# Causal attention: the mask added by VectorE during the row maximum instead of by TensorE products

## The diff under test

TensorE writes the bare scores. VectorE runs one `tensor_tensor_reduce` for each head and row tile: it adds the scores and the mask, times -1, writes the result to `probs` in SBUF as float32, and keeps the minimum, which is the negated maximum. ScalarE then exponentiates `probs` in place with scale -1. The mask gets a block of zeros ahead of it, so that one operand covers both row tiles. TensorE's scores of a later pair now wait for these minima and not for the exponentials, and VectorE waits until the pair that used the same part of `probs` has been transposed.

```diff
-        maskb = at("maskb", 207.3125, [P, P], BF16)
+        maskb = at("maskb", 207.3125, [P, 2, P], BF16)
...
 def exps(b, p):
-                act.wait_ge(negmax_ready, b * (2 * PAIRS) + 2 * p + 2)
+                act.wait_ge(negmax_ready, 4 * (b * PAIRS + p + 1))
...
-                            probs[:, p % 4 // 2, k, lo:hi], ps[:, k, lo:hi], ACT.Exp, bias=negmax[:, o:o + 1],
+                            probs[:, p % 4 // 2, k, lo:hi], probs[:, p % 4 // 2, k, lo:hi], ACT.Exp, scale=-1.0, bias=negmax[:, o:o + 1],
                             accum_out=rowsum[:, t * HEADS + head:t * HEADS + head + 1])
...
 def maxima(b, p):
                 dve.wait_ge(scores_ready, b * PAIRS + p + 1)
-                for t in range(TB):
-                    lo, hi = (0, P) if t == 0 else (P, 3 * P)
-                    nc.vector.reduce_max(negmax.rearrange("p (u g t) -> p u g t", g=2, t=TB)[:, p % 4, :, t],
-                                         ps[:, k0:k1, lo:hi], axis=AX.X, negate=True).then_inc(negmax_ready, 1)
+                if not isinstance(b, int) or b * HEADS + 2 * p > 6:
+
+                    dve.wait_ge(pT_ready, b * HEADS + 2 * p - 6)
+                dve.sem_inc(dve_waited, 1)
+                for k in range(k0, k1):
+                    for t in range(TB):
+                        lo, hi = (0, P) if t == 0 else (P, 3 * P)
+                        o = p % 4 * 4 + (k - k0) * 2 + t
+                        nc.vector.tensor_tensor_reduce(
+                            probs[:, p % 4 // 2, k, lo:hi], ps[:, k, lo:hi],
+                            maskb[:, 1 - t:2, :].rearrange("p x n -> p (x n)"), -1.0, NO_MINIMUM, ALU.add, ALU.min,
+                            negmax[:, o:o + 1]).then_inc(negmax_ready, 1)
...
 def score(b, p, w):
-                    pe.wait_ge(probs_ready, b * PAIRS + p - 1)
+                    pe.wait_ge(negmax_ready, 4 * (b * PAIRS + p - 1))
...
-                        nc.tensor.matmul(ps[:, g, lo:hi], qkT[rows, hg, 0, t * P:(t + 1) * P],
-                                         qkT[rows, hg, 1, 0:(t + 1) * P], start=t == 1, stop=False)
-
-                for g in range(k0, k1):
-                    last = nc.tensor.matmul(ps[:, g, 0:4 * P].rearrange("p (x n) -> p x n", x=2)[:, :, 0:P],
-                                            identb[:, :], maskb[:, :].unsqueeze(1).to_broadcast([P, 2, P]),
-                                            start=False, stop=True)
+                        last = nc.tensor.matmul(ps[:, g, lo:hi], qkT[rows, hg, 0, t * P:(t + 1) * P],
+                                                qkT[rows, hg, 1, 0:(t + 1) * P], start=True, stop=True)
                 last.then_inc(scores_ready, 1)
```

More of the change, by code:

```diff
@@ L19 @@
 MASKED = -9.0e15
+NO_MINIMUM = 3.0e38
 FH, FI = 32, 8
@@ L521, in _ @@
             nc.gpsimd.tensor_copy(identb[:, :], ident[:, :]).then_inc(consts_ready, 1)
-            nc.gpsimd.tensor_copy(maskb[:, :], mask[:, :]).then_inc(consts_ready, 1)
+            nc.gpsimd.memset(maskb[:, 0, :], 0.0).then_inc(consts_ready, 1)
+            nc.gpsimd.tensor_copy(maskb[:, 1, :], mask[:, :]).then_inc(consts_ready, 1)
             def root1(j):
@@ L1091, in _ @@
             round_weights(0)
-            dve.wait_ge(consts_ready, 2)
+            dve.wait_ge(consts_ready, 3)
             dve.wait_ge(xinv_ready, 1)
@@ L1568, in _ @@
         def _(pe):
-            pe.wait_ge(consts_ready, 2)
+            pe.wait_ge(consts_ready, 3)
             def total(k, w):
```

## The computation

```python
qkv = _bitlinear(x, w_qkv).reshape(B, N, 3, H, D)
q, k, v = (qkv[:, :, 0], qkv[:, :, 1], qkv[:, :, 2])
attn = jnp.einsum('bnhd,bmhd->bhnm', q, k) * SCALE
causal = jnp.tril(jnp.ones((N, N), dtype=bool))
attn = jnp.where(causal, attn, NEG)          # NEG = -9e15
attn = jax.nn.softmax(attn, axis=-1)
out = jnp.einsum('bhnm,bmhd->bnhd', attn, v).reshape(B, N, C)
return _bitlinear(out, w_proj)
```

## Where the time went without the edit

| what | value |
| --- | --- |
| median of 3 runs | 794.25 us (789.71 to 795.81) |
| the profiled execution's own time | 797.04 us |
| its span | 795.4 us |
| busy in the span: TensorE, VectorE, ScalarE, GpSimd | 88%, 69%, 50%, 48% |
| chain that ended last: TensorE, VectorE, ScalarE | 63%, 17%, 6% |
| attention, about 60 to 300 us | granted clock 1.00 from 60 to 290 us |

### Its profile

One profiled execution on the slowest core, in us unless ns is written; L12 is line 12 of the kernel. 1 busy time (PEld: TensorE's weight loads), 2 busy tenths in 40 slices (PEclk: granted clock), 3 DMA queues, 4 the chain that ended last, 5 costly groups with the idle time before them and its releaser, 6 DMA issues.

```text
span 795.4 us, 13862 instructions
## 1 busy us (share of the span) xinstructions
PE 701.4 (88%) x4418; PEld 498.4 (63%) x4418; DVE 551.4 (69%) x944; ACT 401.4 (50%) x1075; POOL 381.4 (48%) x325
## 2 busy tenths in 40 slices
PE   1699999999999995499999999999679997999991
PEld 0476766676776672377777777777568883555430
DVE  4456776768677575968989989988758463555275
ACT  4767787777778773212222222222536760565433
POOL 0000031130303215679999999999324552454433
PEclk9879999999999998599999999999899988999986
DMA  9899999999940002115642322424029213444283
GB/s 344 341 300 273 259 160 158 151 146 152 149 73 0 0 2 77 43 52 104 129 119 59 98 80 60 118 59 118 23 42 219 67 60 93 140 134 127 96 260 133
DMA packets 64293, 99.81 MB, mean 125 GB/s; under 512 B 3776, under 2 KB 36544, under 8 KB 63744
## 3 DMA queue, kind: packets, MB, share of 16 engines
q1 hardware_dynamic: 45440, 64.85, 35.3%
q0 software_dynamic: 18816, 34.50, 16.8%
HBM read 91.94 MB, written 50.45 MB: 179 GB/s over the span
## 4 chain that ended last, share of the span: by engine, by line
PE 63%; DVE 17%; ACT 6%; issue 5%; POOL 4%; DMA 3%; SPq 2%; DVEq 0%; POOLq 0%; ACTq 0%
PE ps L1801 21%; PE ps L1992 5%; PE ps L1639 5%; PE ps L1872 4%; PE ps L1653 4%; PE ps L1666 4%; PE ps L1805 3%; PE ps L1608 3%; POOL kv L587 2%; DVE small L1018 2%; PE ps L1845 2%; PE ps L1695 2%; PE ps L1643 2%; PE ps L1617 2%; PE ps L2033 2%
## 5 line engine op out<-in xcount | busy, mean ns | idle before, releaser
L1801 PE MATMUL ps<-kvh,toep 128*128 128x512 f32 x576 | 187.6, 407 | 7.4 <-DVE kvl L1279 7.4
L869 ACT ACTIVATE kvh<-kv 128x1024 fp32r<-128x1024 f32 x64 | 54.1, 847 | 172.0 <-POOL kv L587 172.0
L1801 PEld LDWEIGHTS ps<-kvh,toep 128*128 128x128 f32 x576 | 108.0, 190 | 45.8 <-DVE kvl L1279 11.4
L587 POOL TENSOR_TENSOR kv<-x1T,ctxT 128x1024 f32 (+1 forms) x64 | 125.4, 1978 | 6.6 <-issue 6.4
L1801 PE MATMUL ps<-kvl,toep 128*128 128x512 f32 x288 | 113.5, 394 | 0.0
L1114 DVE TENSOR_REDUCE small<-ps 128x2 f32<-128x256 f32 (+1 forms) x128 | 65.3, 552 | 65.3 <-PE ps L1643 65.2
L761 ACT ACTIVATE probs<-ps,small 128x128 f32<-128x128 f32 (+1 forms) x256 | 105.0, 440 | 3.8 <-DVE small L1114 2.4
L527 POOL TENSOR_TENSOR small<-small 128x2 f32<-128x2 f32 x7 | 4.9, 703 | 206.7 <-DVE small L1162 206.7
L1287 DVE TENSOR_TENSOR prod<-ps,ctxT 128x2048 f32<-128x2048 f32 x32 | 73.3, 2292 | 22.7 <-PE ps L1805 22.7
L769 ACT ACTIVATE probsT<-ps 128x384 f32<-128x384 f32 x128 | 56.2, 493 | 48.4 <-PE ps L1653 47.6
L1297 DVE TENSOR_REDUCE red<-prod 128x256 f32<-128x2048 f32 x32 | 73.2, 2286 | 2.3
(11 more groups left out here) (206 smaller groups left out, 1300.4 us busy)
## 6 DMA issues: line engine op xcount, KB each, us to landing
slot_dram<-kpad SPq DMA_DIRECT2D x1, 17476.0 KB, 144.1
toep_dram<-k_dram SPq DMA_DIRECT2D x1, 16384.0 KB, 69.4
toep<-toep_dram POOLq DMA_DIRECT2D x16, 1024.0 KB, 5.8
w<-w_t POOLq DMA_DIRECT2D x3, 2048.0 KB, 15.1
slot_x<-slot_dram SPq DMA_DIRECT2D x39, 128.5 KB, 2.1
ctxT<-ctx_t SPq DMA_DIRECT2D x1, 4096.0 KB, 29.8
yg<-y_dram SPq DMA_DIRECT2D x16, 256.0 KB, 3.4
out<-orow SPq DMA_DIRECT2D x16, 256.0 KB, 2.0
```

The lines of the kernel that those rows point to most:

```text
L587: nc.gpsimd.tensor_tensor(kv[:, s, mc:mc + 2, :].rearrange("p c (b j i) -> p (c b) j i", b=B, i=FI), over_i(filter_cols(x1T, h)[:, rows, : ...
L1801: last = nc.tensor.matmul(bank(s * C + lc), toep[:, q, hh % 2, part, block_], moving[:, s, mc, :], start=mc == 0 and n == 0, stop=mc == lc ...
```

## Measured

Change in run time: +0.54%.

Over 20 runs of each kernel the changed one took 796.49 us (792.62 to 800.97) and the one before 791.83 us (788.36 to 797.10); the ratio is 1.0054, with a 95% interval of 1.0035 to 1.0073. When both were timed again beside the experiments, the ratio was 1.0033 (1.0006 to 1.0060). The change makes the kernel a little slower, by 0.3% to 0.5%.

A forecast was written before the change was run, and what follows sets the result against it. TensorE's order of work was taken to bound attention, except one VectorE stretch per batch. Saving about 0.8 us in each of seven batches and some 2.5 us in the first gave 8 us off: 786 us, range 775 to 806.

The forecast's parts named there:

- What bounds the kernel: Attention: TensorE's order of work sets the pace, except from the third pair's maxima to the quantised rows' end, where VectorE does.
- five pairs outside VectorE's stretch save 0.33 us each: Attention, outside each batch's VectorE stretch: removing two mask products per pair saves 0.33 us for some five pairs, 1.6 us.
- VectorE's stretch 0.8 us longer: Each batch's stretch up to the quantised rows: three longer maxima on the chain, less some 0.2 us of earlier start.
- The reason given for the 0.33 us: VectorE's maxima: four instructions at 1.0 ns an element and 165 ns fixed take 1.43 us a pair, against 1.10.
- The first batch, 2.5 us off: First of eight attention batches: some 2.5 us saved, as it has less VectorE work.
- The strongest way to the other side: VectorE's stretch: 226 ns accumulator reads add 0.9 us a pair, about 1.9 us a batch, 809 us; slower by over 1%: 0.25.

## Looking back

### Why the prediction was wrong

The forecast was 786 us, 8 us less than before; by the two ratios the kernel became 2.6 to 4.3 us slower. The direction was missed. That the time lies between the forecast's bounds of 775 and 806 us says little, since they lie on both sides of the time before.

**Main cause.** In each batch, VectorE's longer maxima cost what TensorE's missing products bring. With the mask's products alone taken out, and so without the mask, a batch went from 34.23 to 33.11 us and the kernel to 0.9898 of its time; with those products kept and VectorE's and ScalarE's part of the change alone a batch took 35.45 us and the kernel 1.0191; with the whole change, 34.34 us. Most of the gain and all of the loss lie in different stretches of the batch. VectorE sets most of the first, from the products of the values to the transposes of the next batch's quantised rows; TensorE sets most of the second, from there to the next products of the values.

**What bounds the kernel: right.** The forecast said that TensorE's order of work sets the pace except in a stretch of each batch up to the quantised rows, where VectorE does. With VectorE's and ScalarE's part of the change alone, the stretch under TensorE stayed at 18.20 us and the other grew from 16.03 to 17.25.

**The step that failed: five pairs outside VectorE's stretch save 0.33 us each, 1.6 us a batch.** The saving there is 0.80 us, from 18.20 to 17.40. First, the scores of four pairs are made there, not five: the fourth pair's loop already issues the scores of the sixth ahead of the row transposes. Second, a product's time on the chain is not what its removal brings. For three of the four pairs the next work is the product of queries and keys, which took 0.87 us on the chain behind the mask products and 0.98 us directly behind the scores: the mask's 0.32 us included 0.11 us of overlap, and 0.21 us is left. For the fourth the weighing of the values comes next, and it needs the transposes that ScalarE copies. Before, scores and mask covered those copies; afterwards the chain goes through them (a copy to `probsT` of 0.51 us from 173.97 us on), and from the transposes to the values' products 2.76 us became 2.62. Three times 0.21 and 0.14 make 0.77 of the 0.80 us.

**VectorE's stretch 0.8 us longer: 0.91 us, partly by luck.** The forecast took three maxima, each longer by 0.33 us, less 0.2 us for an earlier start. With VectorE's and ScalarE's part of the change alone the three are longer by 0.44, 0.37 and 0.41 us. In the whole change they are 0.12, 0.36 and 0.43 us, as the missing products start the first some 0.3 us earlier. Both terms were too small, and they nearly cancel. The reason given for the 0.33 us did not hold either: it took 1.43 us for four instructions against 1.10 for two. In the traces VectorE is busy 76.1 / 64 = 1.19 us a pair against 65.3 / 64 = 1.02 us, since each new instruction begins while the one before is still ending (one of 0.29 us starts at 155.20, the next at 155.41 us). So it is busy 0.17 us longer a pair, while the chain grows by about 0.4 us. Part of the difference is issue, time in which the engine waits for nothing that the profile shows: ahead of the fourth pair's maxima 0.23 us pass (149.62 to 149.85 us) where 0.04 us did before. No run isolates what causes it.

**The first batch, 2.5 us off: about 1.5 us came, and it is not shown that the change brought them.** The products of the values that close this batch start at 68.7 us before, and at 67.2 and 67.1 us in two profiled executions of the changed kernel. But TensorE's granted clock is at half there for stretches of several microseconds that differ between executions: its mean from 33 to 60 us is 0.75 before, and 0.75 and 0.81 in those two. At the row transposes in the second batch one execution of the changed kernel is 0.5 us ahead (85.50 against 86.02 us) and the other, after a fall of the clock from 72 to 79 us, 1.7 us behind. The last batch loses another 0.57 us; 0.26 us of it are the last two pairs' exponentials, which lie on the chain and take 1.75 us instead of 1.62.

**The strongest way to the other side, an accumulator read for each new instruction at 226 ns: half right.** Every one of the 256 new instructions has its read, but it takes 83 ns and the next addition starts with it (both at 155.41 us), so it adds almost nothing. The Trainium skill, in "Vector Engine (DVE) Microarchitecture Reference", section 3.10, names an instruction that reads VectorE's accumulator, `DVE_READ_ACCUMULATOR`; the trace agrees that the read is an instruction of its own, here under the name `DVE_READ_ACCUMULATOR2_ANT`, with 83 ns for it.

**What stays open.** After the first batch, six batches of 0.11 us and 0.57 us in the last are 1.2 us. The two timings put the loss at 2.6 and 4.3 us, with intervals that begin at 0.5 and 2.8 us. The forecast had no term for the clock. In each of the two profiled executions of the changed kernel its falls lengthened two batches: by about 2 and 1.6 us in one, by 1.6 and 1.5 us in the other. That is enough for the remaining 1 to 3 us; the rest would be larger by the first batch's 1.5 us if the change brought those. But with TensorE's waits filled by six products each, which ended the falls from 60 to 290 us, the median was 794.70 against 795.62 us, a difference within the noise of about 2 us. Whether the falls make up the rest of the loss is therefore not shown. Single traces cannot place it: from the end of attention to the end of the kernel, where the change touches nothing, six profiled executions took between 488 and 493 us.

### What to carry to other kernels

Busy shares over a whole stage hide that the limit moves between engines inside a loop. Split the loop at the points where one engine waits for the other, and sum a change in each part: work taken from one engine counts mainly in its own part (here 0.81 of 1.12 us), work given to the other counts in that one's (all of 1.22 us). And price a removed instruction by what stands behind it: if the next work overlapped with it, or a third engine's result is due at the same moment, less than its duration comes back (here 0.21 and 0.14 us of about 0.32).

### What the hardware showed that was not expected

- TensorE's granted clock fell from 1.00 to 0.50 for about 3 to 4 us after a wait, once for almost 7. In the kernel before, with waits for quantised rows of at most 0.9 and 0.2 us in a batch, it stayed at 1.00 from 60 to 290 us, and so it did with 1.2 and 0.6 us when the mask's products alone were taken out; with VectorE's and ScalarE's part of the change alone, 1.3 and 0.7 us, it fell in one batch, and in the changed kernel, with 1.6 and 1.3 us, in some batches and not in others. A fall behind the first of the two waits cost nothing where the second followed, since TensorE then waited for VectorE anyway (a batch with a fall from 222 to 226 us took 34.34 us); one behind the second cost about 1.6 us, and one in the last batch, which has no second wait, 1.5 us. The Trainium skill, in "TensorE: Matmul & The Clock Gate", section "What's actually happening", describes two levels, 1.2 and 2.4 GHz, and none between them; the rows agree, with 0.50 and 1.00 and mixtures only in windows in which it changes.
- ScalarE's exponential from SBUF in place takes 402 and 505 ns for 128 and 256 columns in one batch, against 384 and 497 ns from PSUM. The Trainium skill, in "VectorE: DVE Perf Modes", section on the TRN2 errata, gives ScalarE 224 cycles of fixed cost from SBUF and 172 from PSUM at 1.2 GHz, an estimate of 43 ns more; the trace shows 18 and 8 ns more, and the measurement decides. The read of ScalarE's accumulator behind it became shorter, 199 ns instead of 227.
